# A state-space block: the diagonal tiles of the drive matmuls stored in groups of four blocks

## The chip, the cores and the metric

The kernel runs on one core of one Trainium2 chip. The metric is the device time of the program in microseconds. It was 1107.45 us in the median of three runs (1106.59, 1107.45, 1112.54).

## The reference, cut to what matters

The input x has 16 sequences of 512 tokens with 128 features. A Mamba-like layer comes first (256 inner channels, 16 states), and then a layer of 8 experts with one expert for each token. The change touches the first layer alone, and of it the input term of the recurrence:

```python
def step(h, inp):
    dt_t, u_t, B_t, C_t = inp
    dA = jnp.exp(dt_t[:, :, None] * A[None])
    dBu = (dt_t * u_t)[:, :, None] * B_t[:, None, :]
    h = dA * h + dBu
    y_t = jnp.sum(h * C_t[:, None, :], axis=-1)
    return (h, y_t)
```

For every token t, channel c and state s the term `dBu` is du(c, t) * B(t, s), with du = delta * u.

## The kernel before, in words

The work goes in 8 chunks of two sequences (1024 tokens). Channels lie on the 128 partitions in two halves, and the 16 states are taken in 8 pairs. So a chunk has 16 steps (half, pair), and each step has two units (b = 0, 1), one for each sequence. For a unit the engines do this, one after the other:

- TensorE (PE) makes the input term in PSUM (`drives`, L1277, matmul at L1291): 8 matmuls, one for each block of 64 tokens. The stationary operand is the transposed du of the block, as a high and a low bf16 part on the two halves of the partitions (`duT`). The moving operand is a diagonal tile `diag`: 128 columns, which are 64 tokens times the 2 states of the pair, with B(t, s) on the diagonal and zero elsewhere. A product with it spreads du over the two states and multiplies by B in one go.
- VectorE (DVE) runs two scans over 512 tokens (L1027), one for each state of the pair.
- GpSimd (POOL) multiplies the states by C (L549).
- PE sums over the states into `y` by transposes (`sums`, L1296, matmul at L1311), two steps later.

PE takes its instructions in order: for each unit first the drives of this step, then the sums of two steps before, then pieces of the preparation of the next chunk and of the end of the last one, at places written out by hand (the lists `PREPARE`, `SCAN`, `FINISH`, L50 to L62). The drive buffer in PSUM has one half for each b, so the drives of a unit wait for the scans of the unit of the same b in the step before. The main loop is `turn`: it scans chunk i, prepares chunk i+1, finishes chunk i-1 and routes chunk i-2.

The tile `diag` in SBUF holds, on each partition, pair, token t of the block, block n, state s, in that order (L161). A matmul reads `diag[:, pair, :, n, :]`: 64 pieces of 2 bf16 values (4 bytes), one every 64 bytes. The tile comes about in two ways:

- For chunk 0 DVE builds it: one instruction of 2048 elements for each pair (`build_diag`, L852), five in the prologue and three within turn 0.
- For each later chunk it goes through DRAM. The values B lie in `bT` (ACT copies them there at L705), transposed, with token t of a block on partition t. `store_diagonals` (L380) writes them with two DMAs to `diag_d`, one for each half of the partitions, in runs of 64 bytes (16 blocks times 2 states), each at a place that is one row and one column further than the one before, so that they come to lie on a diagonal. The rest of `diag_d` is zero: it was blanked once, by 16 DMAs at L411, from a zeroed tile `blank`. `load_diag` (L394) waits for the store (`s_bTout`) and loads one pair with two DMAs, 4096 bytes for each partition.

SP issues these DMAs in a fixed order. In a turn it stores the diagonals of chunk i+1; then for each pair it issues the load of C (`spread_c`, L374) and the loads of that pair's diagonal, once PE has read the pair for the last time in this chunk. PE waits for a pair's loads (`s_dg`) at the first drives of the pair in the next turn. In turn 0 DVE waits ahead of its first scan of step 3 until `diag_d` is blanked (`s_blanked`, L1018), as `blank` lies in the fourth buffer of `h`.

The expert layer at the end (from about 900 us) uses the memory of `diag` for its weights, seen as one flat row for each partition.

Of the kernel before, what the change touches and what calls it, by code (L numbers as in the profile page):

```python
# [6 lines left out]
BF16 = mybir.dt.bfloat16  # L7
I32 = mybir.dt.int32
ALU = mybir.AluOpType
# [3 lines left out]
P = 128  # L13
# [10 lines left out]
BLK = 64  # L24
NBLK = CT // BLK
BLK_B = SEQ // BLK
HALVES = DI // P
PAIRS = STATES // 2
# [35 lines left out]

FIRST_DIAG_PART = 5 * (10.5,) + (STEPS + 0.5, STEPS + 3.5, STEPS + 5)

RUN_OF_T = NBLK * 2
SKEW = BLK * (BLK * RUN_OF_T + RUN_OF_T)

SCATTER_STEP = (5, 6, 7, 7, 8, 8, 9, 9)  # L70
# [23 lines left out]
def adaln_block(nc, x, cT, wmod, w_inT, w_outT, vecs, w_xT, w_dtT, w_routerT, w_fc, w_projT, out):  # L94

    def dram(name, shape, dt):
        return nc.dram_tensor(name, shape, dt, kind="Internal").ap()
# [1 line left out]
    mod_rows_d = dram("mod_rows_d", [BATCH, 2 * D], F32)  # L99
    c_rows_d = dram("c_rows_d", [STATES, CT], BF16)  # L100

    diag_d = dram("diag_d", [2, PAIRS, SKEW], BF16)
    sorted_d = dram("sorted_d", [EXPERTS * RUN + EXPERTS * P, ROW], F32)

    x_v = x.rearrange("(i b) (q p) d -> i p (b q) d", b=CH_B, p=P)
# [2 lines left out]
    with ctx:  # L108
        def sb(name, shape, dt):
            return ctx.enter_context(nc.sbuf_tensor(name, shape, dt))  # L110
# [4 lines left out]
        def sem(name):  # L115
            return ctx.enter_context(nc.semaphore(name))
# [3 lines left out]
        ident_pair = sb("ident_pair", [P, BLK, 2], BF16)  # L120
# [31 lines left out]
        bT = sb("bT", [P, PAIRS, NBLK, 2], BF16)  # L152
# [5 lines left out]
        du_parts = sb("du_parts", [P, NBLK, 2, BLK], BF16)  # L158
        duT = sb("duT", [P, HALVES, NBLK, P], BF16)

        diag = sb("diag", [P, PAIRS, BLK, NBLK, 2], BF16)  # L161
        c_rep = sb("c_rep", [P, PAIRS, 2, CT], BF16)
        decay = sb("decay", [P, 3, 2, CT], F32)
        h = sb("h", [P, H_RING, 2, CT], F32)
# [51 lines left out]

        blank = h[:, H_RING - 1, :, :].rearrange("p s t -> p (s t)").bitcast(BF16)[:, 0:BLK * RUN_OF_T]

# [38 lines left out]
        s_diag = sem("s_diag")  # L257
        s_blank, s_blanked = sem("s_blank"), sem("s_blanked")
# [36 lines left out]
        def known(i, n):  # L295

            return isinstance(i, int) and i < n

        def apart(eng):

            eng.wait_ge(s_const, N_CONST)
# [49 lines left out]
        def _(sp):  # L351
# [28 lines left out]
            def store_diagonals(j):  # L380

                apart(sp)
                sp.wait_ge(s_bT, 2 * (j + 1))
                if known(j, 2):
                    sp.wait_ge(s_blanked, 2 * PAIRS * 16)
                else:
                    for n in range(PAIRS):
                        sp.wait_ge(s_dg[n], 2 * 16 * (j - 1))
                for up in range(2):
                    sp.dma_start(diag_d[up, :, :].rearrange("q (t w) -> t q w", t=BLK)[:, :, 0:RUN_OF_T],  # L390
                                 bT[up * BLK:(up + 1) * BLK, :, :, :].rearrange("p q n s -> p q (n s)")
                                 ).then_inc(s_bTout, 16)

            def load_diag(j, pair):  # L394

                sp.wait_ge(s_bTout, 2 * 16 * j)
                for up in range(2):
                    sp.dma_start(diag[up * BLK:(up + 1) * BLK, pair, :, :, :].rearrange("p t n s -> p (t n s)"),
                                 diag_d[up, pair, 0:BLK * BLK * RUN_OF_T].rearrange("(p w) -> p w", p=BLK)
                                 ).then_inc(s_dg[pair], 16)  # L400

            sp.wait_ge(s_hT, 2)
# [5 lines left out]
            sp.wait_ge(s_blank, 1)  # L408
            for up in range(2):
                for pair in range(PAIRS):  # L410
                    sp.dma_start(diag_d[up, pair, 0:BLK * BLK * RUN_OF_T].rearrange("(p w) -> p w", p=BLK),  # L411
                                 blank[up * BLK:(up + 1) * BLK, :]).then_inc(s_blanked, 16)
            sp.wait_ge(s_modout, 16)

            def turn(i, scan, prepare, finish, route):
# [21 lines left out]
                if prepare:  # L437
                    store_diagonals(i + 1)
                    sp.wait_ge(s_crows, 16 * (i + 2))
                for pair in range(PAIRS):  # L440
                    if prepare:
                        sp.wait_ge(s_hc, 2 * (i * STEPS + PAIRS + pair + 1))
                        spread_c(i + 1, pair)
                        apart(sp)
                        sp.wait_ge(s_drive, 2 * (i * STEPS + PAIRS + pair + 1))
                        load_diag(i + 1, pair)
                    elif scan:
                        sp.wait_ge(s_drive, 2 * (i * STEPS + PAIRS + pair + 1))
                        sp.dma_start(weights[:, pair, 0:HID], w_fc[:, pair, :]).then_inc(s_wts, 16)
                        sp.dma_start(weights[:, pair, HID:2 * HID], w_projT[:, pair, :]).then_inc(s_wts, 16)  # L450
# [367 lines left out]
        def _(dve):  # L818
# [33 lines left out]
            def build_diag(j, pair):  # L852
                if pair == 0:
                    dve.wait_ge(s_bT, 2 * (j + 1))
                dve.tensor_tensor(diag[:, pair, :, :, :],
                                  ident_pair[:, :, :].unsqueeze(2).to_broadcast([P, BLK, NBLK, 2]),
                                  bT[:, pair, :, :].unsqueeze(1).to_broadcast([P, BLK, NBLK, 2]),
                                  ALU.mult).then_inc(s_diag, 1)

            def shifts(n, m, r, sh, s_r, s_done):  # L860
                dve.wait_ge(s_r, n + 1)
# [97 lines left out]
            for part in PARTS:  # L959
                prepare_part(0, part)  # L960
                for pair in range(PAIRS):
                    if FIRST_DIAG_PART[pair] == part:
                        build_diag(0, pair)
# [172 lines left out]
        def _(pe):  # L1136
# [6 lines left out]
            for n, part in enumerate((2, 5)):  # L1143
                last = pe.matmul(drive[0:BATCH, 1, n * D:(n + 1) * D], c_silu[:, :], wmod_sb[:, part * D:(part + 1) * D],
                                 start=True, stop=True)
# [131 lines left out]
            def drives(i, k, b):  # L1277

                half, pair = divmod(k, PAIRS)
                if half == 0 and b == 0:  # L1280
                    if isinstance(i, int) and i == 0:
                        pe.wait_ge(s_diag, pair + 1)
                    else:
                        pe.wait_ge(s_dg[pair], 2 * 16 * i)
                if pair == 0:
                    pe.wait_ge(s_duT, 4 * i + 2 * half + b + 1)
                unit = 2 * (i * STEPS + k) + b
                if not known(unit, 2):
                    pe.wait_ge(s_scan, unit - 1)
                for n in range(BLK_B):  # L1290
                    last = pe.matmul(drive[:, b, n * 2 * BLK:(n + 1) * 2 * BLK],  # L1291
                                     duT[:, half, b * BLK_B + n, :], diag[:, pair, :, b * BLK_B + n, :],
                                     start=True, stop=True)
                last.then_inc(s_drive, 1)

# [155 lines left out]
```

## Time and profile before

| | us |
|---|---|
| median of three runs | 1107.45 |
| profiled execution, its own time | 1107.28 |
| span of the profile, first to last instruction | 1105.2 |
| DVE busy | 938.5 |
| PE busy | 828.7 |
| POOL busy | 746.2 |
| ACT busy | 637.4 |

The profile comes from one execution. The granted clock of TensorE was 0.882 of full speed over the span. Busy PE is not PE at its peak, as matmuls are pipelined: the mean duration of one says how long it is under way, and the time from one to the next has to be taken from a row of several (count, start and length of a timeline row). Idle time of an engine that bounds nothing costs nothing; which wait is on the path is read from the chain that ended last.

### The profile page before, as it was taken

The page shows a single profiled execution, that of the slowest core. Times are in us where ns is not written, and L with a number is a line of the kernel's source. Part 1 is how long each engine was busy: PE and PEld are TensorE (multiplying, and loading weights), DVE is VectorE, ACT ScalarE, POOL GpSimd, SP SyncE. Part 2 cuts the span into 40 slices and gives each one's busy share as a digit, 9 for nine tenths or more (in the row PEclk, how much of TensorE's full clock was granted, in tenths as well). Part 3 has the DMA queues.
Part 4 walks back from the last instruction along what each step waited for, and adds up shares of the span by engine and source line. Part 5 has one row for each costly group of instructions (what it writes and reads, how often), then busy time and mean ns, then how long its engine had stood idle before and what let it go on. Part 6 is the DMA issues. An engine that isn't in the chain of part 4 may idle for free.

```text
span 1105.2 us, 21297 instructions
## 1 busy us (share of the span) xinstructions
PE 828.7 (75%) x6964; PEld 734.7 (66%) x6964; DVE 938.5 (85%) x1328; ACT 637.4 (58%) x877; POOL 746.2 (68%) x411
## 2 busy tenths in 40 slices
PE   3468788877978696779777877787767662599995
PEld 1266677676767575667666667676666652599995
DVE  2599899799987999899879997997899874489885
ACT  4777586667584767566756665668644312234331
POOL 2088698668895887688758875877688534266565
PEclk9689889789996998899879988998898875699998
DMA  2640680078138411851294039302930355445442
GB/s 64 213 109 4 152 183 20 10 180 182 35 74 225 115 48 57 209 133 46 83 228 106 29 79 252 85 29 78 249 73 36 88 185 178 136 129 142 130 141 62
DMA packets 97198, 126.40 MB, mean 114 GB/s; under 512 B 17584, under 2 KB 74240, under 8 KB 97152
## 3 DMA queue, kind: packets, MB, share of 16 engines
q1 hardware_dynamic: 90752, 108.46, 38.7%
q0 software_dynamic: 6400, 17.34, 4.2%
q8 instruction: 27, 0.44, 0.2%
q14 instruction: 19, 0.16, 0.0%
HBM read 96.15 MB, written 25.42 MB: 110 GB/s over the span
## 4 chain that ended last, share of the span: by engine, by line
PE 24%; DVE 21%; issue 14%; ACT 9%; DMA 3%; POOL 2%; SPq 2%; DVEq 2%; ACTq 0%; POOLq 0%
DVE h L1027 13%; PE y L1311 6%; PE drive L1291 5%; ACT decay L609 4%; PE drive L1385 3%; PE y L1398 3%; DVE dt L875 2%; POOL sorted_d L532 2%; PE side L1270 1%; ACT h L628 1%; DMA h<-mod_rows_d 1%; PE side L1230 1%; PE side L1186 1%; DMA sorted_d<-h,slot_i 1%; DVEq L1099 1%
## 5 line engine op out<-in xcount | busy, mean ns | idle before, releaser
L549 POOL TENSOR_TENSOR h<-h,c_rep 128x1024 f32<-128x1024 f32 x250 | 583.9, 2338 | 243.2 <-DVE h L1027 239.5
L1027 DVE TENSOR_TENSOR_SCAN h<-decay,drive 128x512 f32<-128x512 f32 x512 | 587.7, 1199 | 61.6 <-PE drive L1291 53.5
L609 ACT ACTIVATE decay<-dt,a_neg 128x1024 f32<-128x1024 bf16 x256 | 278.2, 1144 | 134.0 <-DVE h L1027 133.9
L1291 PE MATMUL drive<-diag,duT 128*128 128x128 bf16 x2048 | 267.6, 286 | 101.2 <-DVE h L1027 100.8
L1311 PE MATMUL y<-ident_f,h 128*128 128x128 f32 x2048 | 303.5, 297 | 26.7 <-ACT y_sb L736 24.4
L1291 PEld LDWEIGHTS drive<-diag,duT 128*128 128x128 bf16 x2048 | 208.8, 113 | 145.7 <-DVE h L1027 106.5
L1311 PEld LDWEIGHTS y<-ident_f,h 128*128 128x128 f32 x2048 | 261.7, 157 | 30.3 <-ACT y_sb L736 15.2
L571 POOL DMA_INDIRECT out<-h2T,ids x72 | 85.7, 1191 | 69.1 <-DVE h2T L1127 52.3
L806 ACT ACTIVATE u<-drive 128x512 f32<-128x512 f32 x72 | 43.0, 597 | 85.3 <-PE drive L1385 84.1
L532 POOL DMA_INDIRECT sorted_d<-h,slot_i x64 | 65.5, 1023 | 39.4 <-DMA h<-mod_rows_d 13.9
L1385 PE MATMUL drive<-decay,c_rep 128*128 128x128 f32 x576 | 69.5, 280 | 0.7 <-ACT decay L797 0.7
L1385 PEld LDWEIGHTS drive<-decay,c_rep 128*128 128x128 f32 x576 | 67.9, 197 | 1.1 <-ACT decay L797 1.1
L1398 PE MATMUL y<-c_rep,zs 128*128 128x128 f32 x576 | 67.3, 275 | 0.0
L1398 PEld LDWEIGHTS y<-c_rep,zs 128*128 128x128 f32 x576 | 65.7, 192 | 0.0
L1102 DVE COPY c_rep<-diag 128x1024 f32 x72 | 50.3, 699 | 13.1 <-issue 11.0
L1112 DVE TENSOR_TENSOR zs<-u 128x512 f32<-128x512 f32 x72 | 46.2, 690 | 17.7 <-ACT u L806 16.6
L657 ACT COPY duT<-side 128x1024 bf16<-128x1024 bf16 x32 | 30.8, 1015 | 26.7 <-PE side L1230 17.8
L1186 PE MATMUL side<-xin,conv_diag 128*128 128x512 bf16 x128 | 34.2, 406 | 8.3 <-DVE e_dt L928 8.3
L628 ACT ACTIVATE h<-x,shift,rstd 128x128 f32<-128x128 f32 x64 | 25.5, 482 | 22.1 <-DMA sorted_d<-h,slot_i 12.1
L1217 PE MATMUL side<-proj,w_dt 64*128 64x512 bf16 x32 | 14.2, 517 | 29.2 <-ACT h L753 28.9
L684 ACT ACTIVATE u<-side,vec 128x512 f32 (+1 forms) x32 | 21.4, 686 | 19.0 <-PE side L1186 18.9
L875 DVE SCALAR_TENSOR_TENSOR dt<-v_dt,e_dt 128x1024 bf16<-128x1024 bf16 x16 | 29.9, 1870 | 0.0
(147 smaller groups left out, 841.7 us busy)
## 6 DMA issues: line engine op xcount, KB each, us to landing
c_rep<-c_rows_d SPq DMA_DIRECT2D x64, 512.0 KB, 9.9
diag<-diag_d SPq DMA_DIRECT2D x112, 256.0 KB, 10.5
decay<-sorted_d SPq DMA_DIRECT2D x72, 128.0 KB
decay<-sorted_d SPq DMA_DIRECT2D x72, 64.5 KB
x_sb<-x_in SPq DMA_DIRECT2D x9, 512.0 KB, 3.7
diag_d<-h SPq DMA_DIRECT2D x16, 256.0 KB, 10.9
x<-x_in SPq DMA_DIRECT2D x8, 512.0 KB, 11.6
h<-x SPq DMA_DIRECT2D x8, 512.0 KB, 4.0
```

What stands on the lines that cost most here:

```text
L532: pool.indirect_dma_start(out=sorted_d, out_offset=bass.IndirectOffsetOnAxis(ap=slot_i[:, t:t + 1], axis=0), in_=h2[:, t, :], in_offset=No ...
L549: pool.tensor_tensor(hk, hk, c_rep[:, pair, :, b * SEQ:(b + 1) * SEQ], ALU.mult).then_inc(s_hc, 1)
L571: pool.indirect_dma_start(out=out, out_offset=bass.IndirectOffsetOnAxis(ap=ids[:, n, 2 * pair + t:2 * pair + t + 1], axis=0), in_=expert_y ...
L609: last = act.activation(decay[:, DECAY_SLOT[k], s, :], dt[:, half, :], ACT.Exp, scale=a_neg[:, half, 2 * pair + s:2 * pair + s + 1])
L875: dve.scalar_tensor_tensor(dt[:, half, :], v_dt[:, half, :], 0.0, e_dt[:, :], ALU.max, ALU.add).then_inc(s_dt, 1)
L1027: last = dve.tensor_tensor_scan(h[:, k % H_RING, s, t0], decay[:, DECAY_SLOT[k], s, t0], pairs[:, :, s], 0.0, ALU.mult, ALU.add)
L1102: dve.tensor_copy(tile_w[:, RING * n + r, :], flat_weights[:, bass.ds(e * (2 * HID), 2 * HID)]).then_inc(s_tw, 1)
L1112: dve.tensor_tensor(act2[:, r, :], relu[:, r, :], relu[:, r, :], ALU.mult).then_inc(s_sq, 1)
L1291: last = pe.matmul(drive[:, b, n * 2 * BLK:(n + 1) * 2 * BLK], duT[:, half, b * BLK_B + n, :], diag[:, pair, :, b * BLK_B + n, :], start=T ...
L1311: last = pe.matmul(y[:, b, q * P:(q + 1) * P], h[:, k % H_RING, s, t0:t0 + P], ident_f[:, :], start=first and q == 0, stop=final and q == ...
L1385: last = pe.matmul(drive[:, r // 2, (r % 2) * HID + c * P:(r % 2) * HID + (c + 1) * P], tile_w[:, RING * n + r, c * P:(c + 1) * P], sorted ...
L1398: last = pe.matmul(y[:, r // 2, (r % 2) * D:(r % 2 + 1) * D], act2[:, r, c * P:(c + 1) * P], tile_w[:, RING * n + r, HID + c * D:HID + (c ...
```

## The change

The 16 blocks are split into 4 groups of 4. In `diag` the order becomes pair, group, token t, and then a run of 4 blocks times 2 states (16 bytes). A matmul still reads 64 pieces of 4 bytes, now one every 16 bytes. In DRAM each pair has 4 squares, one for each group, with runs of 16 bytes on the diagonal. The stores write 16-byte runs, the loads and the blanking move 4 pieces of 1024 bytes for each partition where they moved one of 4096, and DVE builds a pair with 4 instructions of 512 elements. The number of matmuls, DMAs and waits stays as it is, and so does the number of bytes.

```diff
--- before.py
+++ after.py
@@ -64,7 +64,9 @@
 
 FIRST_DIAG_PART = 5 * (10.5,) + (STEPS + 0.5, STEPS + 3.5, STEPS + 5)
 
-RUN_OF_T = NBLK * 2
+GROUP = 4
+GROUPS = NBLK // GROUP
+RUN_OF_T = GROUP * 2
 SKEW = BLK * (BLK * RUN_OF_T + RUN_OF_T)
 
 SCATTER_STEP = (5, 6, 7, 7, 8, 8, 9, 9)
@@ -99,7 +101,7 @@
     mod_rows_d = dram("mod_rows_d", [BATCH, 2 * D], F32)
     c_rows_d = dram("c_rows_d", [STATES, CT], BF16)
 
-    diag_d = dram("diag_d", [2, PAIRS, SKEW], BF16)
+    diag_d = dram("diag_d", [2, PAIRS * GROUPS, SKEW], BF16)
     sorted_d = dram("sorted_d", [EXPERTS * RUN + EXPERTS * P, ROW], F32)
 
     x_v = x.rearrange("(i b) (q p) d -> i p (b q) d", b=CH_B, p=P)
@@ -158,7 +160,7 @@
         du_parts = sb("du_parts", [P, NBLK, 2, BLK], BF16)
         duT = sb("duT", [P, HALVES, NBLK, P], BF16)
 
-        diag = sb("diag", [P, PAIRS, BLK, NBLK, 2], BF16)
+        diag = sb("diag", [P, PAIRS, GROUPS, BLK, RUN_OF_T], BF16)
         c_rep = sb("c_rep", [P, PAIRS, 2, CT], BF16)
         decay = sb("decay", [P, 3, 2, CT], F32)
         h = sb("h", [P, H_RING, 2, CT], F32)
@@ -388,15 +390,16 @@
                         sp.wait_ge(s_dg[n], 2 * 16 * (j - 1))
                 for up in range(2):
                     sp.dma_start(diag_d[up, :, :].rearrange("q (t w) -> t q w", t=BLK)[:, :, 0:RUN_OF_T],
-                                 bT[up * BLK:(up + 1) * BLK, :, :, :].rearrange("p q n s -> p q (n s)")
+                                 bT[up * BLK:(up + 1) * BLK, :, :, :].rearrange("p q (g n) s -> p (q g) (n s)", n=GROUP)
                                  ).then_inc(s_bTout, 16)
 
             def load_diag(j, pair):
 
                 sp.wait_ge(s_bTout, 2 * 16 * j)
                 for up in range(2):
-                    sp.dma_start(diag[up * BLK:(up + 1) * BLK, pair, :, :, :].rearrange("p t n s -> p (t n s)"),
-                                 diag_d[up, pair, 0:BLK * BLK * RUN_OF_T].rearrange("(p w) -> p w", p=BLK)
+                    sp.dma_start(diag[up * BLK:(up + 1) * BLK, pair, :, :, :].rearrange("p g t w -> p g (t w)"),
+                                 diag_d[up, pair * GROUPS:(pair + 1) * GROUPS, 0:BLK * BLK * RUN_OF_T].rearrange(
+                                     "g (p w) -> p g w", p=BLK)
                                  ).then_inc(s_dg[pair], 16)
 
             sp.wait_ge(s_hT, 2)
@@ -408,8 +411,10 @@
             sp.wait_ge(s_blank, 1)
             for up in range(2):
                 for pair in range(PAIRS):
-                    sp.dma_start(diag_d[up, pair, 0:BLK * BLK * RUN_OF_T].rearrange("(p w) -> p w", p=BLK),
-                                 blank[up * BLK:(up + 1) * BLK, :]).then_inc(s_blanked, 16)
+                    sp.dma_start(diag_d[up, pair * GROUPS:(pair + 1) * GROUPS, 0:BLK * BLK * RUN_OF_T].rearrange(
+                                     "g (p w) -> p g w", p=BLK),
+                                 blank[up * BLK:(up + 1) * BLK, :].unsqueeze(1).to_broadcast(
+                                     [BLK, GROUPS, BLK * RUN_OF_T])).then_inc(s_blanked, 16)
             sp.wait_ge(s_modout, 16)
 
             def turn(i, scan, prepare, finish, route):
@@ -852,10 +857,12 @@
             def build_diag(j, pair):
                 if pair == 0:
                     dve.wait_ge(s_bT, 2 * (j + 1))
-                dve.tensor_tensor(diag[:, pair, :, :, :],
-                                  ident_pair[:, :, :].unsqueeze(2).to_broadcast([P, BLK, NBLK, 2]),
-                                  bT[:, pair, :, :].unsqueeze(1).to_broadcast([P, BLK, NBLK, 2]),
-                                  ALU.mult).then_inc(s_diag, 1)
+                for g in range(GROUPS):
+                    last = dve.tensor_tensor(diag[:, pair, g, :, :].rearrange("p t (n s) -> p t n s", s=2),
+                                             ident_pair[:, :, :].unsqueeze(2).to_broadcast([P, BLK, GROUP, 2]),
+                                             bT[:, pair, g * GROUP:(g + 1) * GROUP, :].unsqueeze(1).to_broadcast(
+                                                 [P, BLK, GROUP, 2]), ALU.mult)
+                last.then_inc(s_diag, 1)
 
             def shifts(n, m, r, sh, s_r, s_done):
                 dve.wait_ge(s_r, n + 1)
@@ -1289,7 +1296,7 @@
                     pe.wait_ge(s_scan, unit - 1)
                 for n in range(BLK_B):
                     last = pe.matmul(drive[:, b, n * 2 * BLK:(n + 1) * 2 * BLK],
-                                     duT[:, half, b * BLK_B + n, :], diag[:, pair, :, b * BLK_B + n, :],
+                                     duT[:, half, b * BLK_B + n, :], diag[:, pair, (b * BLK_B + n) // GROUP, :, n % GROUP * 2:(n % GROUP + 1) * 2],
                                      start=True, stop=True)
                 last.then_inc(s_drive, 1)
```

## Rows read from the trace of the kernel before

**Rows 1.** The page, part 1: busy us (share of the span) and instructions of each engine.

```profile
PE 828.7 (75%) x6964; PEld 734.7 (66%) x6964; DVE 938.5 (85%) x1328; ACT 637.4 (58%) x877; POOL 746.2 (68%) x411
```

**Rows 2.** The page, part 4: the chain that ended last, by engine and by line.

```profile
PE 24%; DVE 21%; issue 14%; ACT 9%; DMA 3%; POOL 2%; SPq 2%; DVEq 2%; ACTq 0%; POOLq 0%
DVE h L1027 13%; PE y L1311 6%; PE drive L1291 5%; ACT decay L609 4%; PE drive L1385 3%; PE y L1398 3%; DVE dt L875 2%; POOL sorted_d L532 2%; PE side L1270 1%; ACT h L628 1%; DMA h<-mod_rows_d 1%; PE side L1230 1%; PE side L1186 1%; DMA sorted_d<-h,slot_i 1%; DVEq L1099 1%
```

**Rows 3.** The page, part 5: busy us, mean ns of one, idle before, releaser.

```profile
L1027 DVE TENSOR_TENSOR_SCAN h<-decay,drive 128x512 f32<-128x512 f32 x512 | 587.7, 1199 | 61.6 <-PE drive L1291 53.5
L1291 PE MATMUL drive<-diag,duT 128*128 128x128 bf16 x2048 | 267.6, 286 | 101.2 <-DVE h L1027 100.8
L1311 PE MATMUL y<-ident_f,h 128*128 128x128 f32 x2048 | 303.5, 297 | 26.7 <-ACT y_sb L736 24.4
```

**Rows 4.** Line L1291 alone, who waited for it: us in total, times.

```profile
  DVE h L1027: 53.5, 45
```

**Rows 5.** Timeline of PE: start us, length us, engine, line, operation, out<-in, count.

```profile
350.59 1.04 PE L1291 MATMUL drive<-diag,duT 128*128 128x128 bf16 x8
...
356.73 1.05 PE L1291 MATMUL drive<-diag,duT 128*128 128x128 bf16 x8
...
361.82 1.04 PE L1291 MATMUL drive<-diag,duT 128*128 128x128 bf16 x8 [1.41 <-DVE h L1027]
...
395.09 1.06 PE L1230 MATMUL side<-ident_b,du_parts 128*128 128x128 bf16 x16
```

**Rows 6.** Windows: us, busy PE, PEld, DVE, ACT, POOL, then PEclk, DMA share, GB/s.

```profile
350.00:352.00 2.00, 2.00 (x15) 2.00 (x16) 0.78 (x3) 0.26 (x1) 1.28 (x1) 0.50 1.04 330
...
362.00:363.00 1.00, 1.00 (x11) 1.00 (x10) 0.79 (x2) 1.00 (x2) 1.00 (x1) 1.00 0.98 332
395.00:396.00 1.00, 1.00 (x20) 0.99 (x19) 1.00 (x2) 0.26 (x1) 0.92 (x2) 1.00 0.00 0
```

**Rows 7.** Line L1230 alone from 395 to 397 us: duration ns min/median/max.

```profile
L1230 PE MATMUL side<-ident_b,du_parts x16: 219/219/220, 395.1 to 395.9; 128*128 128x128 bf16 x16
```

**Rows 8.** Timeline of DVE, columns as in rows 5.

```profile
37.13 5.76 DVE L855 TENSOR_TENSOR diag<-ident_pair,bT 128x2048 bf16<-128x2048 bf16 x5 [1.83 <-ACT bT L705]
42.81 1.22 DVE L867 SCALAR_TENSOR_TENSOR e_dt<-l_dt,e_dt 128x1024 f32<-128x1024 f32 x1
...
71.67 4.54 DVE L1027 TENSOR_TENSOR_SCAN h<-decay,drive 128x512 f32<-128x512 f32 x4
...
382.59 0.20 DVE L1001 TENSOR_TENSOR first<-probs,peak 128x64 bf16<-128x64 f32 x1
```

**Rows 9.** Line L855 alone: duration ns min/median/max, first and last start us.

```profile
L855 DVE TENSOR_TENSOR diag<-ident_pair,bT x8: 1194/1217/1232, 37.1 to 85.1; 128x2048 bf16<-128x2048 bf16 x8
```

**Rows 10.** Timeline of ACT, columns as in rows 5.

```profile
40.84 1.15 ACT L641 ACTIVATE l_dt<-e_dt,ones_f 128x1024 f32<-128x1024 f32 x1
```

**Rows 11.** Timeline of the DMA queue of SP: both loads of pair 0.

```profile
338.30 1.96 SPq L398 DMA_DIRECT2D diag<-diag_d  x2
```

**Rows 12.** Line L398 alone from 335 to 340.3 us: issues, and issue to landing.

```profile
L398 SPq DMA_DIRECT2D diag<-diag_d x2: 497/958/1418, 338.3 to 338.8; - x2
...
DMA to landing us min/median/max: 3.8/4.2/4.7
```

**Rows 13.** DMA queue from 118 to 121.2 us: packets, MB, share of 16 engines.

```profile
q1 hardware_dynamic: 1066, 0.11, 27.6%
```

**Rows 14.** DMA queue from 388 to 391.7 us, columns as in rows 13.

```profile
q1 hardware_dynamic: 1040, 0.52, 47.9%
```

**Rows 15.** DMA queue from 344 to 364 us, columns as in rows 13.

```profile
q1 hardware_dynamic: 1590, 5.47, 103.7%
```

**Rows 16.** The page, part 3: DMA queue over the whole span.

```profile
q1 hardware_dynamic: 90752, 108.46, 38.7%
```

**Rows 17.** Line L411 alone from 57 to 62 us: issues, and issue to landing.

```profile
L411 SPq DMA_DIRECT2D diag_d<-h x2: 2382/2468/2555, 56.8 to 59.4; - x2
...
DMA to landing us min/median/max: 8.4/9.1/9.9
```

## The prediction, made before the changed kernel was run

> **What bounds the kernel now.** I read the page's busy shares first: DVE 938.5 us, PE 828.7 us and POOL 746.2 us of 1105.2 us [rows 1]. No engine is full, so the bound changes hands. The chain that ended last says how: PE 24%, DVE 21%, and by line the scans L1027 with 13%, the sums L1311 with 6% and the drives L1291 with 5% [rows 2]. The costliest groups say who waits for whom. The scans stood idle 61.6 us, of which 53.5 us ended with a drive matmul; the drives stood idle 101.2 us, nearly all for a scan [rows 3]. The two form a ring: the drives of a unit need the scans of the unit of the same b a step before, and the scans need the drives. Where PE also has pieces of other chunks to do, it comes late, and DVE waits: 45 times, 1.2 us each on average [rows 4].
>
> The change touches the pace of the drives, so I read it from the timeline. Eight drives take 1.04 us from the first start to the last end [rows 5]. With 286 ns for one [rows 3] the step from one to the next is (1040 - 286) / 7 = 108 ns. The transposes of du, also bf16 with 128 columns, but with a moving operand that lies in one piece (`ident_b`), take 1.06 us for sixteen [rows 5] and 219 ns for one [rows 7]: (1060 - 219) / 15 = 56 ns. Both rows are at clock 1.00 [rows 6], which is 2.4 GHz. So at full clock the drives go at half the pace of matmuls of the same shape. At clock 0.50 (1.2 GHz, from 350 to 352 us) the eight drives take 1.04 us as well [rows 5, 6]. So at full clock it is not the array that sets their pace. What differs is the moving operand: 64 pieces of 4 bytes, one every 64 bytes, at 1.7 ns a piece (108 / 64).
>
> **The change part by part: the drives.** No row shows a matmul with pieces every 16 bytes. It could go at 56 ns (the fetch of neighbouring pieces is cheaper) or at 108 ns (the cost is one for each jump, however far). It could hardly be slower than now, since the jump only becomes shorter. The nearest row is that of the drives themselves: as many pieces of the same size. I take 108 ns, no change: nothing in the rows says that it is the distance, and not the jump, that is paid for. If it is 56 ns, that is the first rival below.
>
> The Trainium skill (SBUF — State Buffer, Specifications (TRN2)) says that SBUF has lines of 16 bytes, that two hits in a line are needed for full bandwidth, and that each step to a new line is penalized. By it two bf16 values in each line would be enough, so the drives would run at 56 ns already; the trace disagrees with 108 ns. Its other half, a price for each new line, fits the trace, and by it nothing changes: 64 pieces touch 64 lines at 64 bytes apart and at 16 bytes apart.
>
> **The build on DVE, chunk 0.** Each of the 8 pairs now takes 4 instructions of 512 elements where it took one of 2048. The elements are the same, so three fixed parts are added. An instruction of 64 f32 elements takes 0.20 us and one of 1024 takes 1.22 us [rows 8]: (1.22 - 0.20) / 960 = 1.06 ns an element, which leaves a fixed part of 0.20 - 0.07 = 0.13 us. In a queue some of it overlaps: five builds take 5.76 us where one takes 1.217 [rows 8, 9], so the step is (5.76 - 1.217) / 4 = 1.136 us, and 0.08 us is hidden. A split pair costs 3 x 0.05 to 3 x 0.13 us more, 0.15 to 0.4; I take 0.2. In the prologue the five builds are on the path: the next DVE instruction starts right behind them at 42.81 [rows 8], while the input that it needs from ACT was there at 40.84 + 1.15 = 41.99 [rows 10]. The other three stand between scans of turn 0, where DVE has no gap. So 8 x 0.2 = +1.6 us (1.2 to 3.2).
>
> **The store.** Per chunk it makes 2 x 64 x 32 = 4096 packets of 16 bytes in place of 1024 of 64 bytes. The first store stood alone: 1066 packets in 3.2 us at 27.6% of 16 engines [rows 13], so 0.276 x 3.2 x 16 / 1066 = 13 ns each at most (a few packets of the next load are in it). 4096 of these are 4096 x 13 / 16 = 3.3 us against 0.8: +2.5 us. If bytes alone counted it would be 0. The upper end is the mean over all packets of the queue, 0.387 x 1105.2 x 16 / 90752 = 75 ns [rows 16]: 19.2 us, +18.4. I take +2.5, since packets of 64 bytes are the nearest. What hides it: SP holds the loads of pair 0 until the store has landed, issues them at 338.30 [rows 11], the second at 338.8, and they land 4.7 us after issue at the latest [rows 12], so by 343.5. The first drives that need them are those of the next turn, at 356.73 [rows 5]. That is 13 us of slack. The later loads shift by the same 2.5 us, and each is needed a step later than the one before. Behind the wait on SP also stand the loads of C and, in the next turn, those of x; they have more. Cost 0.
>
> The Trainium skill (DMA: Bandwidth & Descriptors, "Why small descriptors are slow") gives each packet a fixed overhead of some 3 cycles beside one for each 32 bytes. A run of 64 bytes then costs 5 and one of 16 bytes 4, and the store would be an estimated 4 x 4 / 5 = 3.2 times as long, against my 4. The sum would be the same, as both are hidden.
>
> **The loads.** 4096 packets of 1024 bytes in place of 1024 of 4096 bytes for each chunk. Packets of 512 bytes, the loads of x, cost 0.479 x 3.7 x 16 / 1040 = 27 ns, or 55 ns for 1000 bytes [rows 14]. The stretch in which the big packets of C and the diagonals fill the engines costs 1.037 x 20 x 16 / 5470 = 61 ns for 1000 bytes [rows 15]. Small pieces are not dearer there. Cost 0. If each packet took 13 ns extra, the 3072 new ones would add 2.5 us over a stretch of 30 us, still within the slack.
>
> **The blanking.** The last of its 16 DMAs is issued at 59.4 and the latest landing time is 9.9 us [rows 17], so it ends by 69.3. DVE needs it at 71.67, the first scan of step 3 [rows 8]. The slack is 2.4 us. 3072 more packets at 13 ns over 16 engines are 2.5 us, so this costs 0 to 0.1, and 0 by bytes. I take 0; the memset of the smaller blank tile is long over.
>
> **The sum.** The profiled execution took 1107.28 us (span 1105.2 and 2.1 around it), 0.2 below the median of the runs. 1107.3 + 1.6 + 0 + 0 + 0 = 1108.9. I forecast 1109 us, no change: what a measurement of this kernel can tell from none is about 0.5%, or 5.5 us. Its own range is 1105 to 1114, as the bursts of DMA shift and the clock of PE falls at other places.
>
> **Rivals.** *The pieces 16 bytes apart go at full pace.* For it: the trace shows that the moving operand is what slows the drives, and a memory could well serve neighbours quicker. Against it: the number and the size of the pieces stay. Price: eight drives end 7 x 0.052 + 0.06 = 0.42 us sooner at full clock and not at all at half clock. The chain holds 5% of 1105 us of drives [rows 2], 55 us, or 55 / 0.86 = 64 groups (8 x 0.108 us is what a group adds to the queue of PE). The mean clock of 0.882 says that 24% of the time was at half clock (0.118 / 0.5). So 64 x 0.76 x 0.42 = 20 us. By the waits: 45 x 0.42 = 19 us [rows 4]. Of this a third goes to what is late next, the scans in a row and ACT's pieces. That gives -13 + 1.6: 1096 us, with a range of 1088 to 1104.
>
> *The 16-byte stores eat the slack.* They go to DRAM in writes far below those of any row. The point from which it decides is (13 + 0.8) x 16 / 4096 = 54 ns a packet. Then SP holds back the first loads, PE waits for `s_dg[0]` at the head of each turn, and behind it stand the sums, on which the scans wait for a free buffer of h, and so DVE. At 65 ns the store takes 16.6 us, 2.8 us over the slack, in 6 or 7 turns: +17 us, and with the build 1126. For it: mean packets in busy stretches cost 75 ns [rows 16]. Against it: these are mostly far larger.
>
> *The change doesn't do what it says:* the split builds overlap fully, and the store and loads are as now. That gives 1107, and can't be told from my forecast.
>
> **Chances.** No change by the forecast and the last rival 0.64; full pace 0.23; stores 0.09; other small costs that add up to over 5.5 us (blanking, loads against C) 0.04. So faster 0.23, same 0.64, slower 0.13. The range goes from 1091, which takes in most of the first rival, to 1117.
>
> **What would show it.** Right: the timeline of the changed kernel has eight drives in 1.04 us at clock 1.00; DVE waits for L1291 as long as before (some 53 us); four builds take 1.3 to 1.4 us a pair, so the step behind them starts 1 us later in the prologue; the DMAs of L390 land 2 to 3 us later; no drive waits for a DMA. Wrong: eight drives in some 0.62 us means the first rival, and the waits of the scans fall; an idle row of L1291 that ends with a DMA into `diag` means the second.

## The result, and the profile after

The changed kernel takes 1122.79 us in the median (1120.34 to 1124.2, 4 runs) against 1107.02 (1106.03 to 1112.54, 4 runs) before. The ratio is 1.0157, with a 95% interval of 1.0121 to 1.0193. So it is slower by 15.8 us between the medians and by 17.4 us by the ratio. Medians are of all executions, while ratios leave out the slow ones (over 1.5% above the quickest of the same kernel; 3 of 6 in e9, 3 of 12 in e6, 2 of 12 in e5). I had forecast 1109 and no change, with a range up to 1117; the prediction was wrong.

The page of the kernel after, its parts 1, 4 and 5 (columns as in [rows 1 to 3]):

```profile
PE 838.9 (75%) x6943; PEld 748.0 (67%) x6964; DVE 944.7 (84%) x1352; ACT 637.4 (57%) x877; POOL 744.0 (66%) x411
...
DVE h L1034 12%; PE y L1318 8%; PE drive L1298 7%; PE drive L1392 3%; ACT decay L614 3%; PE y L1405 3%; DVE dt L882 2%; POOL sorted_d L537 2%; PE side L1277 1%; PE side L1193 1%; PE side L1237 1%; DMA h<-mod_rows_d 1%; DVE e_dt L874 1%; DVEq L1106 1%; DMA decay<-sorted_d 1%
...
L1034 DVE TENSOR_TENSOR_SCAN h<-decay,drive 128x512 f32<-128x512 f32 x512 | 588.4, 1200 | 71.7 <-PE drive L1298 63.5
...
L1298 PE MATMUL drive<-diag,duT 128*128 128x128 bf16 x2048 | 279.5, 294 | 95.2 <-DVE h L1034 94.7
```

The line numbers have moved by up to 7: the scans are L1034, the drives L1298, the builds L861. Two things stand out. PE gained 10 us of busy time, and the drives were busy 279.5 us against 267.6, with 294 ns for one against 286 [rows 3]. The waits of the scans for the drives grew from 53.5 to 63.5 us [rows 4] (taken alone that number means little, as the table behind e7 shows), and the chain holds 7% of drives and 8% of sums in place of 5% and 6% [rows 2].

The timeline of DVE of the kernel after, with the builds and the scans next to them:

```profile
37.36 6.80 DVE L861 TENSOR_TENSOR diag<-ident_pair,bT 128x512 bf16<-128x512 bf16 x20 [1.83 <-ACT bT L710]
...
55.03 4.55 DVE L1034 TENSOR_TENSOR_SCAN h<-decay,drive 128x512 f32<-128x512 f32 x4 [4.88 <-PE drive L1298]
59.50 3.37 DVE L861 TENSOR_TENSOR diag<-ident_pair,bT 128x512 bf16<-128x512 bf16 x4
62.79 4.54 DVE L1034 TENSOR_TENSOR_SCAN h<-decay,drive 128x512 f32<-128x512 f32 x4
...
90.71 3.34 DVE L861 TENSOR_TENSOR diag<-ident_pair,bT 128x512 bf16<-128x512 bf16 x4
93.98 11.21 DVE L1034 TENSOR_TENSOR_SCAN h<-decay,drive 128x512 f32<-128x512 f32 x10
```

In the prologue 20 instructions take 6.80 us, 1.36 for each pair. Within turn 0 four of them take 3.37 us. The line view of L861 shows that one instruction of each four is to blame:

```profile
L861 DVE TENSOR_TENSOR diag<-ident_pair,bT x32: 394/418/2359, 37.4 to 93.6; 128x512 bf16<-128x512 bf16 x32
```

(min, median and max in ns). Median 418, but the longest took 2359 ns. What ran at that time on GpSimd, first in the kernel before and then in the kernel after (timelines of POOL):

```profile
56.21 5.21 POOL L549 TENSOR_TENSOR h<-h,c_rep 128x1024 f32<-128x1024 f32 x2 [49.61 <-DVE h L1027]
```

```profile
57.51 4.40 POOL L554 TENSOR_TENSOR h<-h,c_rep 128x1024 f32<-128x1024 f32 x2 [52.19 <-DVE h L1034]
```

Before, the two multiplications took 5.21 us: the second one took 3.06 us where 2.14 is the median, as it stood still while DVE built. After, they took 4.40 us, and it was DVE that was late. That is the first half of the loss. The Trainium skill (SBUF — State Buffer, Who interferes with whom) says that a DVE instruction with both inputs in SBUF contends with a GpSimd instruction that reads SBUF, and that the one issued first holds the shared pair of ports for its whole length while the other stands still. The trace agrees: the one instruction that was late took 2.36 us in place of 0.42, and a multiplication of GpSimd takes 2.14 in the median.

### The profile page after: what moved, and what is told of

Its sections match the earlier page's. It is cut to its first block, busy times and chain, and to the rows that moved or that the text cites. A ratio compares the mean times of both kernels' runs of the same rounds, so it can differ in the third digit from the quotient of the medians.

```text
span 1119.8 us, 21300 instructions
## 1 busy us (share of the span) xinstructions
PE 838.9 (75%) x6943; PEld 748.0 (67%) x6964; DVE 944.7 (84%) x1352; ACT 637.4 (57%) x877; POOL 744.0 (66%) x411
## 4 chain that ended last, share of the span: by engine, by line
PE 29%; DVE 19%; issue 13%; ACT 7%; DMA 3%; POOL 2%; SPq 2%; DVEq 2%; ACTq 0%; POOLq 0%
DVE h L1034 12%; PE y L1318 8%; PE drive L1298 7%; PE drive L1392 3%; ACT decay L614 3%; PE y L1405 3%; DVE dt L882 2%; POOL sorted_d L537 2%; PE side L1277 1%; PE side L1193 1%; PE side L1237 1%; DMA h<-mod_rows_d 1%; DVE e_dt L874 1%; DVEq L1106 1%; DMA decay<-sorted_d 1%
## 5 line engine op out<-in xcount | busy, mean ns | idle before, releaser
L1034 DVE TENSOR_TENSOR_SCAN h<-decay,drive 128x512 f32<-128x512 f32 x512 | 588.4, 1200 | 71.7 <-PE drive L1298 63.5
L1298 PE MATMUL drive<-diag,duT 128*128 128x128 bf16 x2048 | 279.5, 294 | 95.2 <-DVE h L1034 94.7
L1318 PE MATMUL y<-ident_f,h 128*128 128x128 f32 x2048 | 308.2, 300 | 30.5 <-ACT y_sb L741 28.3
L1298 PEld LDWEIGHTS drive<-diag,duT 128*128 128x128 bf16 x2048 | 217.4, 114 | 138.5 <-DVE h L1034 97.1
L1318 PEld LDWEIGHTS y<-ident_f,h 128*128 128x128 f32 x2048 | 266.8, 159 | 34.4 <-ACT y_sb L741 20.6
L537 POOL DMA_INDIRECT sorted_d<-h,slot_i x64 | 65.1, 1017 | 39.5 <-issue 13.9
L1193 PEld LDWEIGHTS side<-xin,conv_diag 128*128 128x128 bf16 x128 | 12.5, 106 | 33.7 <-DVE e_dt L935 20.1
```

Source lines behind the costliest of these rows:

```text
L537: pool.indirect_dma_start(out=sorted_d, out_offset=bass.IndirectOffsetOnAxis(ap=slot_i[:, t:t + 1], axis=0), in_=h2[:, t, :], in_offset=No ...
L1034: last = dve.tensor_tensor_scan(h[:, k % H_RING, s, t0], decay[:, DECAY_SLOT[k], s, t0], pairs[:, :, s], 0.0, ALU.mult, ALU.add)
L1193: last = pe.matmul(dst, conv_diag[:, half, tap, :], xin[:, half, b, tap:tap + SEQ], start=tap == 0, stop=tap == TAPS - 1)
L1318: last = pe.matmul(y[:, b, q * P:(q + 1) * P], h[:, k % H_RING, s, t0:t0 + P], ident_f[:, :], start=first and q == 0, stop=final and q == ...
```

## The experiments

Each kernel is set against the kernel before on the same chip.

**e1: the pace of the drives at eight distances.** Pair n reads its pieces at the n-th distance:

```diff
-                                     duT[:, half, b * BLK_B + n, :], diag[:, pair, :, b * BLK_B + n, :],
+                    flat[:, 0:BLK * step].rearrange("p (t w) -> p t w", w=step)[:, :, 0:2]   # step 2, 4, 6, 8, 12, 16, 24, 32
```

> The kernel before, but each pair's drive matmuls read 64 pieces of 4 bytes at a distance of their own: pair 0 every 4 bytes (in one piece), then every 8, 12, 16, 24, 32, 48 and 64 bytes (so the drive term is wrong, its work is the same). At 64 bytes the trace of the kernel before shows 110 ns from one drive to the next and 286 ns for one, at 16 bytes that of the changed kernel 116 and 294. 
The timeline of PE of this kernel, one row for each distance. L1312 reads every 64 bytes, L1310 every 48, L1308 every 32, L1306 every 24, L1304 every 16, L1302 every 12, L1300 every 8 and L1298 every 4. The rows are chosen from stretches at full clock (granted 1.00; around the row of L1298 it was 0.92):

```profile
505.32 1.07 PE L1310 MATMUL drive<-diag,duT 128*128 128x128 bf16 x8
...
511.06 1.04 PE L1312 MATMUL drive<-diag,duT 128*128 128x128 bf16 x8
...
544.62 1.09 PE L1304 MATMUL drive<-diag,duT 128*128 128x128 bf16 x8
546.65 1.09 PE L1306 MATMUL drive<-diag,duT 128*128 128x128 bf16 x8
...
578.91 0.61 PE L1298 MATMUL drive<-diag,duT 128*128 128x128 bf16 x8
...
586.70 0.63 PE L1300 MATMUL drive<-diag,duT 128*128 128x128 bf16 x8 [1.40 <-DVE h L1027]
589.48 0.86 PE L1302 MATMUL drive<-diag,duT 128*128 128x128 bf16 x8 [1.27 <-DVE h L1027]
...
610.21 1.10 PE L1308 MATMUL drive<-diag,duT 128*128 128x128 bf16 x8
```

The line view of PE gives the mean of one at five of them (busy us, mean ns):

```profile
L1308 PE MATMUL drive<-diag,duT 128*128 128x128 bf16 x256 | 35.5, 296 | 1.4 <-DVE h L1027 1.4
L1304 PE MATMUL drive<-diag,duT 128*128 128x128 bf16 x256 | 34.8, 293 | 15.3 <-DVE h L1027 15.0
...
L1312 PE MATMUL drive<-diag,duT 128*128 128x128 bf16 x256 | 33.6, 287 | 1.2 <-DVE h L1027 1.2
L1302 PE MATMUL drive<-diag,duT 128*128 128x128 bf16 x256 | 30.4, 279 | 26.7 <-DVE h L1027 26.6
...
L1300 PE MATMUL drive<-diag,duT 128*128 128x128 bf16 x256 | 21.8, 231 | 35.2 <-DVE h L1027 35.1
```

Eight drives take 0.61 us in one piece, 0.63 at 8 bytes, 0.86 at 12, 1.09 at 16 and 24, 1.10 at 32, 1.07 at 48 and 1.04 at 64. From one to the next that is (0.63 - 0.231) / 7 = 57 ns at 8 bytes, (1.09 - 0.293) / 7 = 114 ns at 16 and (1.04 - 0.287) / 7 = 108 ns at 64. (The expectations name 116 and 110, from start to start inside a row of eight; the difference of 6 ns is the same.) What counts is whether a second piece lies in the same 16 bytes. The row at 12 bytes fits: if the tile starts at such a boundary, the 64 pieces touch 48 stretches of 16 bytes, where they touch 32 at 8 bytes and 64 from 16 on, and (0.86 - 0.279) / 7 = 83 ns lies between. Beyond 16 bytes the distance matters little, and a longer one is even a little better. Powers of two don't stand out. The whole kernel took 1114.11 us in its single run, although its first two pairs had quick drives.

**e2: the changed kernel with one build instruction.** The identity was laid out in runs of 8, so that one instruction of 2048 elements builds a pair:

```diff
-                for g in range(GROUPS):
-                    last = dve.tensor_tensor(diag[:, pair, g, :, :]...
+                dve.tensor_tensor(diag[:, pair, :, :, :],
+                                  ident_run[:, :, :].unsqueeze(1).to_broadcast([P, GROUPS, BLK, RUN_OF_T]), ...
```

> The changed kernel with the diagonal of chunk 0 built by one DVE instruction of 2048 elements for each pair again. Theory A (the split builds let GpSimd in between: the second of four took 2.36 us in turn 0): DVE regains 3 x 2.1 us in turn 0 and 1.0 us in the prologue, so 7 us of the 15.7 lost: 1115 to 1116. Theory B (the slower pace of the drives, or the stores, make up nearly all of the loss): under 2 us regained, 1121 or more.

It took 1114.88 us, ratio to before 1.0068 (1.0051 to 1.0086), so 7.5 us of the loss are left by the ratio: 9.9 of 17.4 us are gone, or 7.9 between the medians. The line view of its builds:

```profile
L860 DVE TENSOR_TENSOR diag<-y_sb,bT x8: 1193/1217/1230, 37.6 to 85.6; 128x2048 bf16<-128x2048 bf16 x8
```

All 8 take 1.2 us again, those in turn 0 as well. Its drives remain as slow as in the kernel after (279.5 us busy, 294 ns).

**e3: the kernel before with the builds split in four.**

```diff
-                dve.tensor_tensor(diag[:, pair, :, :, :], ...
+                for g in range(4):
+                    last = dve.tensor_tensor(diag[:, pair, :, g * 4:(g + 1) * 4, :], ...
```

> The kernel before with only the builds split into four instructions of 512 elements. Theory A: 7 us slower than before, 1114, with the second instruction of each build in turn 0 at some 2.3 us. Theory B: within 2 us of before.

1116.68 us, ratio 1.0072 (1.0048 to 1.0097), so 8.0 us slower by the ratio and 9.1 between the medians. Its timelines of DVE and, in the second fence, of POOL show the same pair as in the kernel after:

```profile
59.14 3.37 DVE L856 TENSOR_TENSOR diag<-ident_pair,bT 128x512 bf16<-128x512 bf16 x4
```

```profile
57.15 4.40 POOL L549 TENSOR_TENSOR h<-h,c_rep 128x1024 f32<-128x1024 f32 x2 [50.55 <-DVE h L1029]
```

Theory A is borne out from both sides.

**e4: the kernel before with drives that read every 16 bytes.**

```diff
-                                     ... diag[:, pair, :, b * BLK_B + n, :],
+                                     ... diag[:, pair, :, :, :]. ... .rearrange("p (g t w) -> p g t w", g=4, w=8)[
+                                         :, (b * BLK_B + n) // 4, :, n % 4 * 2:(n % 4 + 1) * 2],
```

> The kernel before with only the drive matmuls changed to read pieces every 16 bytes (of the old tile, so the drive term is wrong, its work is the same). Theory M (the drives at 116 in place of 110 ns cost what is left of the loss): 6 to 9 us slower than before, 1113 to 1116. Theory S (the stores in 16-byte runs cost it): within 2 us of before.

1115.39 us, ratio 1.0065 (1.0048 to 1.0082), so 7.2 us slower by the ratio and 7.9 between the medians. The line view of PE, then that of DVE for the scans and for `shift` (minus mean times 1/std, 8 elements):

```profile
L1291 PE MATMUL drive<-diag,duT 128*128 128x128 bf16 x2048 | 279.5, 294 | 85.3 <-DVE h L1027 84.8 <-ACT duT L657 0.3
```

```profile
L1027 DVE TENSOR_TENSOR_SCAN h<-decay,drive 128x512 f32<-128x512 f32 x512 | 588.6, 1200 | 76.3 <-PE drive L1291 68.1 <-DVE total L988 3.7 <-DVE probs L995 1.7
...
L862 DVE SCALAR_TENSOR_TENSOR shift<-mv,rstd 128x8 f32<-128x8 f32 x17 | 2.5, 145 | 6.5 <-ACT rstd L617 6.5
```

The drives have the busy time and the duration of those of the kernel after, and its waits of the scans for drives are 68.1 us, 14.6 more than before. Of these, 5.6 us are made up for, as DVE is busy 932.9 us and not 938.5 (`shift` takes 2.5 us here and 10.6 before; e11 shows what stretches it). The 9.0 that are left are of the size of the 7.2 measured. Theory M holds.

**e5: the kernel before with drives that read every 8 bytes.** The edit is that of e4 with 8 groups of 2 blocks.

> The kernel before with only the drive matmuls changed to read pieces every 8 bytes (of the old tile, so the drive term is wrong, its work is the same). They go at 58 ns in place of 110 at full clock. Theory P (a quicker pace is worth what the slower one costs, by the ring of drives and scans): 7.5 us for 6 ns means far more here; by the waits of DVE 45 x 0.42 = 19 us at most, 10 to 20 us faster than before. Theory C (PE with less to do loses its full clock, and the other matmuls pay it back): within 5 us of before, and a granted clock well under 0.88; the run with mixed distances (1114 us, clock 0.861) speaks for it.

1109.92 us in the median of 12, ratio 0.9984 (0.9951 to 1.0018). PE's busy time fell by 71.5 us, from 828.7 to 757.2, and the kernel got no faster: the scans wait 13.0 us less for the drives, but DVE is busy 14.2 us more (table behind e7). Part 1 of its page:

```profile
PE 757.2 (68%) x6943; PEld 661.1 (60%) x6964; DVE 952.7 (86%) x1328; ACT 637.4 (57%) x877; POOL 745.3 (67%) x411
```

Theory P fails, though it had just held in e4 for a change of 6 ns in the other direction.

**e6 and e11: groups of two blocks, a whole kernel.** The changed kernel of e2 with `GROUP = 2`.

> A whole kernel with right output: groups of two blocks (pieces every 8 bytes, runs of 8 bytes in DRAM, loads in pieces of 512 bytes) and one build instruction for each pair. Its stores have 8192 packets for each chunk. Theory P: as fast as the run with drives at 8 bytes alone, plus what the stores cost; at the 21 ns a packet and engine of the first store of the changed kernel they take 11 us alone and some 20 in the bursts, 10 more than there, and of 13 us of slack 5 are gone already, so 0 to 2 us in each turn. 1095 to 1105. Theory C: 1107 to 1120. If the stores eat the slack, drives wait for a DMA into the tile at the head of each turn.

> The kernel with groups of two blocks and one build again, beside the one with the shifts on GpSimd, for a comparison on one chip: 1093 to 1112 in single runs as before, 1106 in the median.

The ratios are 0.9992 (0.9966 to 1.0017) and 0.9994 (0.996 to 1.0028), the medians 1106.48 and 1105.81 us of 12 each: no different from before. Single runs went from 1093.56 to 1112.63 us, those of the kernel before on this chip from 1096.89 to 1118.83. The profiled execution of e6 was its quickest (1093.56), so I read that of e11 (span 1105.7, clock 0.866). First its waits (us in total, times, longest), then the line view of DVE in the kernel before (L862, L867, L935) and in e11 (L867, L872, L940), the timeline of DVE and the timeline of POOL:

```profile
DVE h L1032 <- PE drive L1296: 35.1, 32, 4.8
PE drive L1296 <- DMA diag<-diag_d: 26.5, 15, 3.8
```

```profile
L867 DVE SCALAR_TENSOR_TENSOR e_dt<-l_dt,e_dt 128x1024 f32<-128x1024 f32 x16 | 22.6, 1416 | 0.8 <-ACT l_dt L641 0.7
L935 DVE TENSOR_TENSOR x<-x,e_dt 128x512 f32<-128x512 f32 x16 | 22.3, 1391 | 0.3
...
L862 DVE SCALAR_TENSOR_TENSOR shift<-mv,rstd 128x8 f32<-128x8 f32 x17 | 10.6, 623 | 7.0 <-ACT rstd L617 7.0
```

```profile
L872 DVE SCALAR_TENSOR_TENSOR e_dt<-l_dt,e_dt 128x1024 f32<-128x1024 f32 x16 | 26.4, 1649 | 3.3 <-ACT l_dt L646 3.3
L940 DVE TENSOR_TENSOR x<-x,e_dt 128x512 f32<-128x512 f32 x16 | 25.4, 1587 | 0.3
L867 DVE SCALAR_TENSOR_TENSOR shift<-mv,rstd 128x8 f32<-128x8 f32 x17 | 22.3, 1314 | 7.2 <-ACT rstd L622 7.2
```

```profile
315.74 4.56 DVE L867 SCALAR_TENSOR_TENSOR shift<-mv,rstd 128x8 f32<-128x8 f32 x1
...
324.76 0.14 DVE L867 SCALAR_TENSOR_TENSOR shift<-mv,rstd 128x8 f32<-128x8 f32 x1
```

```profile
315.06 0.96 POOL L537 DMA_INDIRECT sorted_d<-h,slot_i  x1 [0.30 <-issue]
316.05 4.22 POOL L554 TENSOR_TENSOR h<-h,c_rep 128x1024 f32<-128x1024 f32 x2
322.70 4.36 POOL L554 TENSOR_TENSOR h<-h,c_rep 128x1024 f32<-128x1024 f32 x2 [2.43 <-DVE h L1032]
```

The scans wait 18 us less for the drives (35.1 against 53.5). But an operation of 8 elements, which takes 0.14 us at the seam between two multiplications of GpSimd (at 324.76, where the first of the pair from 322.70 ends), took 4.56 us at 315.74: it ended at 320.30, right behind two multiplications (316.05 + 4.22 = 320.27). Its row starts 0.3 us before theirs, so who starts first in the timeline doesn't tell here who waits; why GpSimd had the ports stays open. In the kernel before this group of 17 was busy 10.6 us, here 22.3. Two more groups with both inputs in SBUF grew as well, `e_dt` by 3.8 us and `x` by 3.1. The three together are 18.6 us, as much as the waits lost (18.4). The stores of 8-byte runs also make the drives wait for DMAs, 15 times and 26.5 us in total; before there was no such wait. It costs nothing that shows: e5, which has no such stores, is no faster than e6 and e11.

**e7: the changed kernel without its slower builds and drives.** One build instruction, and drives that read every 64 bytes; the DMAs are those of the change.

> The changed kernel with one build instruction for each pair and with drives that read pieces every 64 bytes (so the drive term is wrong, its work is the same). Left of the change are the stores in 16-byte runs, the loads and the blanking in pieces of 1024 bytes. If builds and pace are the whole loss: within 2 us of before. If the DMAs cost something: over 1110.

1107.68 us, ratio 0.9994 (0.9962 to 1.0025). The stores, the loads and the blanking cost nothing that shows; the interval goes from 4.2 us faster to 2.8 us slower. The line view of DVE:

```profile
L1032 DVE TENSOR_TENSOR_SCAN h<-decay,drive 128x512 f32<-128x512 f32 x512 | 588.3, 1201 | 71.4 <-PE drive L1296 63.5 <-DVE total L993 3.3 <-DVE probs L1000 1.7
...
L867 DVE SCALAR_TENSOR_TENSOR shift<-mv,rstd 128x8 f32<-128x8 f32 x17 | 2.5, 146 | 6.5 <-ACT rstd L622 6.5
```

The scans wait 63.5 us for the drives, exactly as in the kernel after, though the drives are as quick as before and the time is that of before. So this wait has to be read together with DVE's busy time. In the profiled executions (us):

| kernel | its own time | scans wait for drives | DVE busy | sum of the two |
|---|---|---|---|---|
| before | 1107.28 | 53.5 | 938.5 | 992.0 |
| e7 | 1106.61 | 63.5 | 930.9 | 994.4 |
| e4 | 1113.06 | 68.1 | 932.9 | 1001.0 |
| after | 1121.71 | 63.5 | 944.7 | 1008.2 |
| e5 | 1112.45 | 40.5 | 952.7 | 993.2 |
| e11 | 1107.60 | 35.1 | 955.0 | 990.1 |
| e6, same kernel as e11 | 1093.56 | 31.0 | 946.7 | 977.7 |

The time less the sum stays between 112 and 119 us. e7 against before shows the trade: DVE is busy 7.6 us less, mostly at `shift`, and its scans wait 10.0 us more. e6 and e11 are one kernel, and 12.4 of the 14.0 us between their profiled executions stand in these two numbers.

**e8: the kernel before with the builds split in two.** The edit is that of e3 with `range(2)`.

> The kernel before with the builds split into two instructions of 1024 elements. Theory A (GpSimd takes the shared access once, at the first seam, and DVE waits out its instruction): the three builds in turn 0 cost 2 us more each, as with four instructions; in the prologue, where GpSimd is idle, some 0.07 us more each: 6 us slower than before. Theory F (each new instruction adds its fixed part): a third of the loss of the split in four, 2 to 3 us.

1113.96 us, ratio 1.005 (1.0023 to 1.0077), 5.5 us slower (2.5 to 8.5). The timeline of DVE of this kernel, then the view of L856 alone (min, median and max in ns):

```profile
57.66 3.24 DVE L856 TENSOR_TENSOR diag<-ident_pair,bT 128x1024 bf16<-128x1024 bf16 x2
```

```profile
L856 DVE TENSOR_TENSOR diag<-ident_pair,bT x16: 660/686/2628, 36.3 to 89.2; 128x1024 bf16<-128x1024 bf16 x16
```

Two instructions took 3.24 us where four took 3.37. The price is paid once for each build, at the first seam. A fixed part for each instruction would have made it a third. The interval of the time alone can't exclude a third of e3's 8.0 us, 2.7; the rows do.

**e9 and e10: the shifts on GpSimd.** In each turn DVE computes minus mean times 1/std twice; here GpSimd does it, as two operations:

```diff
+                    if k == 10 and finish:
+                        shifts(i - 1, mv2, rstd2, shift2, ...)   # on GpSimd
+                    if k == 11 and prepare:
+                        shifts(i + 2, mv, rstd, shift, ...)
```

> The kernel before with the two shift computations of each turn (minus mean times 1/std, 8 elements) moved from DVE to GpSimd, as two tensor operations there. Theory H (a DVE operation with both inputs in SBUF is held until GpSimd's running multiplication ends): in the trace of before two of 16 shifts were held for 8.1 us in total, so DVE regains these and it gets 4 to 8 us faster, 1100 to 1104. Theory N (the wait only moves to the next DVE operation, or GpSimd pays for the added work): within 3 us of before or slower.

> The kernel with groups of two blocks and one build instruction, with the shifts on GpSimd. Its drives are twice as quick, and there five of 16 shifts were held for 19.0 us in total, with 31.0 us of waits of the scans for drives against 53.5. Theory H: what the quick drives give back in held operations was the shifts for the most part, so this one is 12 to 19 us faster than before, 1088 to 1095. Theory C (the lost full clock of PE, or other operations held in their place): no faster than the kernel with the shifts on DVE, 1103 to 1107.

Both came out slower: e9 at 1127.97 us in the median of 6 (1115.44 to 1136.29) and 1.0113 (1.0044 to 1.0181), e10 at 1114.21 us and 1.0089 (1.0056 to 1.0122), against 1105.81 us of e11 beside it. The trace of e10, the line view of DVE and then the waits:

```profile
L974 DVE COPY h<-number_all 128x8 int32 (+1 forms) x8 | 18.5, 2312 | 19.3 <-DMA sorted_d<-h,slot_i 19.3
```

```profile
ACT h L647 <- POOL shift L548: 36.7, 7, 9.4
```

The copy of 8 token numbers, which stands behind the shift on DVE, is now the one that is held: 18.5 us in 8 copies, 7.2 us before. And ACT waits 36.7 us for the shifts, because GpSimd gets to them only behind its multiplications. Which of the two makes the kernel slower wasn't separated. Theory H named a real cost, but moving this one operation doesn't save it. The small operations that are held there have to be rearranged as a whole, and that wasn't tried.

## Why the prediction was wrong, step by step

- *The drives.* I wrote that they "could hardly be slower than now, since the jump only becomes shorter". They became slower: 114 ns in place of 108, and e4 shows that this costs 7.2 us. It is the first failed step. I had bounded this term below by nothing worse than no change, with an argument in place of a row. The estimate of 108 ns itself was near (6%), but the drives are 2048 matmuls on a ring that PE and DVE take turns in. 2048 x 6 ns is 12 us of PE, of which 7 came out as time. Why pieces 16 to 48 bytes apart go slower than those 64 bytes apart stays open.
- *The build.* The fixed part was sized well: (6.80 - 5.76) / 5 = 0.21 us a pair in the prologue, against 0.2. In turn 0 the same split cost 3.37 - 1.23 = 2.1 us a pair, ten times what I took. I counted "8 x 0.2" for all pairs and left out that GpSimd runs in turn 0 and not in the prologue. The builds before took 1.194 to 1.232 us wherever they stood [rows 9], and that looked like proof that their place doesn't matter. It was GpSimd that waited for those in turn 0: the rule of the Trainium skill cited above says that the order of issue decides who waits, so an unstretched row of DVE tells only that DVE was not the one that waited. Price: 1.0 + 3 x 2.1 = 7.4 us worked out; measured by the ratios, 9.9 (e2) and 8.0 (e3), and between the medians 7.9 and 9.1. This is the second failed step.
- *The store.* I took +2.5 us and it cost more, but was hidden as said. The first one landed 6.5 us after issue in the median where it took 2.2; in the turn shown, 14.2 where it took 9.8. SP was also held for 11 us in its issue, which I had not expected. The rows of the kernel after, the DMA queue of SP, then from issue to landing of the two loads of pair 0, then the drives that need them:

```profile
339.91 11.09 SPq L392 DMA_DIRECT2D diag_d<-bT  x2
...
355.77 1.26 SPq L400 DMA_DIRECT2D diag<-diag_d  x2
```

```profile
DMA to landing us min/median/max: 4.7/4.9/5.1
```

```profile
369.26 1.09 PE L1298 MATMUL drive<-diag,duT 128*128 128x128 bf16 x8
```

  The loads land by 356.4 + 5.1 = 361.5, and 8 of the 13 us of slack are left. e7 finds no cost. At 8-byte runs the slack is used up (e11), and there the mechanism of the second rival appears, without the time it was given.
- *The loads and the blanking.* No cost, as said: the last blanking DMA is issued at 65.1 and lands 4.9 us later, and the first scan of step 3 comes at 75.11, delayed by the builds.
- *The sum.* By the ratios 8.0 us (e3, builds) and 7.2 us (e4, pace) are 15.2, against a loss of 17.4 with an interval of 13.4 to 21.4; between the medians 9.1 and 7.9 are 17.0, against 15.8. So nothing large is missing, but the two terms stood in my sum as 1.6 and 0.
- *The first rival*, the full pace, was priced at 13 us of gain. e5 and e11 show that the price was wrong too: with a drive every 57 ns in place of 108, the gain is nil. Of the 19 us by the waits, the waits did fall by 18. I had let a third go to what is late next; in the trace of e11 all of it came back on DVE, 11.7 us as held shifts and 6.9 in two other groups. That is read from one execution and not shown by an experiment: e9 and e10, which moved the shifts, only moved the loss. The clock fell as well, from 0.877 to 0.889 in the runs of the kernel before on this chip to 0.863 to 0.876 in those of e5, e6 and e11, with PE less busy; what that costs was not separated.
- *The second rival*, stores that eat the slack, had the right sign and the wrong place. The slower side had a chance of 0.13 in all. Its two real causes were not among the cases.

## What to carry to other kernels

Before an instruction of DVE is split, look at what GpSimd does meanwhile: where they contend, a seam can let the other engine in for its whole instruction. The duration of one engine's row doesn't tell whether there was contention, so look at both engines' rows for a stretched instruction. For strided reads by TensorE count the pieces in each 16 bytes, not the distance: with pieces of 4 bytes, as here, two of them there go at full pace, one at half. Read the waits of an engine together with its busy time, as one can grow at the other's cost while the time stays. And a quicker engine is worth only what the next holder of the ring leaves of it: measure the ideal case first, as e5 did, before a layout is built for it.

## What the runs showed of the hardware that I had not expected

- With 64 pieces of 4 bytes, a matmul of 128 columns goes at 57 ns at 8 bytes apart, 114 at 16 and 108 at 64. The Trainium skill (SBUF — State Buffer, Specifications (TRN2)) asks for two hits in a line of 16 bytes. If one piece of two bf16 values counts as one hit, that is what e1 shows; I had counted it as two.
- A DVE operation of 8 elements with both inputs in SBUF took 4.56 us beside two multiplications of GpSimd, and 0.14 at a seam between two. The scans, which run beside GpSimd all the time, stay at 1199 to 1201 ns in every kernel.
- A DMA of 2048 runs of 16 bytes, issued into a busy queue, held SP's issue for 8.7 to 10.4 us, where one of 512 runs of 64 bytes took up to 1.8.
